# Graph attention on 8 cores: two heads alternating over the adjacency chunks, own nodes first in x, no TensorE warm-up

### What is the reference?

```python
ht = (h @ W).reshape(n_nodes, 4, 32).transpose(1, 0, 2)
src = einsum('hnd,hd->hn', ht, a[:, :32, 0])
tgt = einsum('hnd,hd->hn', ht, a[:, 32:, 0])
e = src[:, :, None] + tgt[:, None, :]
e = where(e >= 0, e, 0.01 * e)
e = where(adj_mat[None] > 0, e, -9e15)
attn = softmax(e, axis=-1)
h_prime = einsum('hnm,hmd->hnd', attn, ht)
out = layernorm(x + h_prime.transpose(1, 0, 2).reshape(n_nodes, 128))
```

### What was edited?

The order of the groups becomes: heads 0 and 1 alternate on each chunk, then head 2, then head 3. Each core's copy of x and of the adjacency columns is rotated so that the core's own nodes come first; the separate transfer of the own nodes is gone, and the host lays each x piece and each adjacency chunk out contiguously. The 36 warm-up matmuls are gone; 16 matmuls are put between the score rows and the first group. Score rows of heads 1 to 3 get PSUM banks of their own, and the projection's fills use the accumulator's banks. ScalarE sums x in two pieces instead of five, the larger (3,072 columns) after all feature copies. VectorE makes 22 comparisons of head 0 instead of 16. Xor groups go from 7 to 4. VectorE makes all conversions, as before. The last head's sums are reduced straight from PSUM and multiplied afterwards.

```diff
+X_CUTS = (0, 512, 1024, 2048, 3072, 4096)
...
-    RUNS = ((8, 8, 8, 8), (8, 8, 16), (16, 16), (16, 16))
-    run_tiles = [(h, sum(RUNS[h][:n]), sum(RUNS[h][:n + 1])) for h in range(H) for n in range(len(RUNS[h]))]
+    GROUPS = [(h, b) for b in range(G) for h in range(2)] + [(h, b) for h in range(2, H) for b in range(G)]
+    place_of = {group: g for g, group in enumerate(GROUPS)}
+    last_of = [place_of[h, G - 1] for h in range(H)]
+    below_slot = [g // 2 + g % 2 * OWN_CSLOTS for g in range(CSLOTS)]
+    run_tiles = [(h, n * 8, n * 8 + 8) for n in range(4) for h in range(2)]
+    run_tiles += [(2, n * 8, n * 8 + 8) for n in range(4)] + [(3, 0, 16), (3, 16, 32)]
     TINY = float(2.0 ** -100)
...
-    BY_XOR = ((0,), (0, 0, 0, 1, 0, 0, 0, 0), (0, 0, 0, 1), (0, 0, 0, 1, 1, 0, 1, 1))
-    BESIDES = {0: "css", 1: "sc", 2: "css", 3: "sc", 4: "css", 5: "sc", 6: "sss", 7: "ss",
-               8: "s", 9: "s", 10: "s", 11: "sr", 12: "sr", 13: "s", 14: "s", 15: "",
-               16: "s", 17: "s", 18: "s", 19: "r", 20: "sr", 21: "s", 22: "sm", 23: "d",
-               24: "sa", 25: "si", 26: "sq", 27: "yr", 28: "wr", 29: "md", 30: "ai"}
-    BY_VECTOR = tuple(range(16))
-    BEFORE_TMAX, BEFORE_TCOL, BEFORE_TDIFF = 12, 14, 16
-    ES_AT, MEAN_AT, MEAN_READ_AT = 6, 1, 9
-    BEFORE_EXP = 3
-    EARLY = {7: 1, 9: 1}
+    XOR_GROUPS = (26, 28, 30, 31)
+    BESIDES = {0: "sss", 1: "cs", 2: "ss", 3: "cs", 4: "ss", 5: "cs", 6: "ss", 7: "cs",
+               8: "ss", 9: "cs", 10: "ss", 11: "cs", 12: "ss", 13: "cs", 14: "ss", 15: "ss",
+               16: "rrs", 17: "ss", 18: "s", 19: "rs", 20: "rss", 21: "sm", 22: "sd", 23: "sa",
+               24: "si", 25: "sq", 26: "sy", 27: "rr", 28: "m", 29: "da", 30: "i"}
+    BY_VECTOR = tuple(place_of[0, n // GT] * GT + n % GT for n in range(22))
+    BEFORE_TMAX, BEFORE_TCOL, BEFORE_TDIFF = 18, 20, 22
+    ES_AT, MEAN_AT, MEAN_READ_AT = 6, 3, 9
+    SUMS = ((0, 1024), (1024, 4096))
+    SUM_AFTER = 3
     LAST_PIECES = ((0, 2), (2, 3), (3, 4))
-    WARM = 36
+    WARM, IDLE = 0, 16
...
-        xoT = sb("xoT", [P, ROWS], fp32)
...
+        xoT = xT[:, 0:ROWS]
...
-        ring = ctx.enter_context(nc.psum_tensor("ring", [P, RING, BANK], fp32))
+        srows = ctx.enter_context(nc.psum_tensor("srows", [P, H - 1, BANK], fp32))
...
-        srow = [acc[:, 2 * HEAD_BANKS - 1, 0:ROWS]] + [ring[:, i, 0:ROWS] for i in range(H - 1)]
+        fills = [acc[:, i, 0:PER * WIDE] for i in range(RING)]
+        srow = [acc[:, RING, 0:ROWS]] + [srows[:, i, 0:ROWS] for i in range(H - 1)]
...
-            sp.dma_start(xoT[:, :], x_own_t).then_inc(xo_in, 16)
             for i in range(XCH):
-                sp.dma_start(xT[:, X_CUTS[i]:X_CUTS[i + 1]], x_t[:, X_CUTS[i]:X_CUTS[i + 1]]).then_inc(x_in[i], 16)
+                sp.dma_start(xT[:, X_CUTS[i]:X_CUTS[i + 1]],
+                             x_t[F * X_CUTS[i]:F * X_CUTS[i + 1]].rearrange("(p c) -> p c", p=F)).then_inc(x_in[i], 16)
             for k in range(G):
                 if k >= ASLOTS:
                     sp.wait_ge(adj_converted, k - ASLOTS + 1)
                 sp.dma_start(adj_rows[:, k % ASLOTS, :],
-                             adj_t[:, k * GC:(k + 1) * GC]).then_inc(adj_in[k % ASLOTS], 16)
+                             adj_t[k]).then_inc(adj_in[k % ASLOTS], 16)
...
-                h, g, i = k // T, k // GT, k % GT
-                if k == own_late[0]:
+                g, i = k // GT, k % GT
+                h, b = GROUPS[g]
+                if k == first_own[h]:
+                    if h:
+                        act.wait_ge(srow_filled, h + 1)
+                    else:
+                        act.wait_ge(scores_copied, 1)
+                if k == first_late:
                     act.wait_ge(proj_filled, FILLS)
+                    act.wait_ge(srow_filled, H)
+                    act.wait_ge(s_filled, 1)
+                    act.wait_ge(x_summed, len(SUMS))
                 if g >= CSLOTS and i == 0:
                     act.wait_ge(k_ready, g - CSLOTS + 1)
-                nc.scalar.activation(below[g % CSLOTS][:, i * ROWS:(i + 1) * ROWS].bitcast(fp8), srow[h], ACT.Sign,
-                                     bias=t[:, k % T, h:h + 1], saturate=False).then_inc(below_ready, 1)
+                nc.scalar.activation(below[g % CSLOTS][:, i * ROWS:(i + 1) * ROWS].bitcast(fp8),
+                                     srow[h] if h else s_negative[:, :], ACT.Sign, bias=t[:, b * GT + i, h:h + 1],
+                                     scale=1.0 if h else -1.0, saturate=False).then_inc(below_ready, 1)
...
+            def sum_nodes(n):
+                first, end = SUMS[n]
+                for i in range(XCH):
+                    if first <= X_CUTS[i] < end:
+                        act.wait_ge(x_in[i], 16)
+                nc.scalar.activation(unread[:, first:end], xT[:, first:end], ACT.Copy,
+                                     accum_out=x_sums[:, n:n + 1]).then_inc(x_summed, 1)
...
-                for i in range(XCH):
-                    if first * P < X_CUTS[i + 1] <= end * P:
-                        act.wait_ge(x_in[i], 16)
-                        nc.scalar.activation(unread[:, X_CUTS[i]:X_CUTS[i + 1]], xT[:, X_CUTS[i]:X_CUTS[i + 1]], ACT.Copy,
-                                             accum_out=x_sums[:, i:i + 1]).then_inc(x_summed, 1)
-                if p in EARLY:
-                    act.wait_ge(scores_copied, 1)
-                    for _ in range(EARLY[p]):
-                        act.wait_ge(proj_read, own_tiles[0] // PER + 1)
-                        compare(own_tiles.pop(0))
+                if p == SUM_AFTER:
+                    sum_nodes(0)
             act.wait_ge(proj_read, FILLS)
-            for _ in range(BEFORE_EXP):
-                compare(own_tiles.pop(0))
+            sum_nodes(1)
...
-            def weigh(i):
-                after_step()
+            def sum_last(i):
                 if i < HEAD_BANKS - 1:
                     dve.wait_ge(first_summed, 1)
                 else:
                     dve.wait_ge(group_summed, ALLG)
-                first = (H - 1) % 2 * NT + i * JB
+                link_bank(i, sum_parts(H - 1, i))
+            def weigh(i):
+                after(i)
                 link_bank(i, nc.vector.tensor_tensor(
-                    weighted[:, rows[i], 0:2 * PARTS, :].rearrange("p j (z c) k -> p j z (c k)", z=2),
-                    places[:, first:first + JB, 0:2 * KP].rearrange("p j (z c) -> p j z c", z=2),
-                    es[:, H - 1, rows[i], :].unsqueeze(3).broadcast_to([P, JB, 2, KP]), ALU.mult))
-            def sum_weighted(i):
+                    joined[:, H - 1, rows[i]], joined[:, H - 1, rows[i]],
+                    es[:, H - 1, rows[i]].unsqueeze(3).broadcast_to([P, JB, 2, K]), ALU.mult))
+            def subtract(i):
                 after(i)
-                link_bank(i, nc.vector.tensor_reduce(last_head[:, rows[i], :],
-                                                     weighted[:, rows[i], :, :].rearrange("p j s k -> p j k s"), AX.X, ALU.add))
+                link_bank(i, nc.vector.tensor_tensor(last_head[:, rows[i]], joined[:, H - 1, rows[i], 1, :],
+                                                     joined[:, H - 1, rows[i], 0, :], ALU.subtract))
+            def add_mean(i):
+                after(i)
+                link_bank(i, nc.vector.tensor_tensor(
+                    last_head[:, rows[i]], last_head[:, rows[i]],
+                    meanw[:, H - 1, :].unsqueeze(1).broadcast_to([P, JB, K]), ALU.add))
...
+            sum_last(0)
             weigh(0)
-            sum_weighted(0)
+            subtract(0)
+            add_mean(0)
             add_to_rows(0)
+            sum_last(1)
+            take_stats(0)
             weigh(1)
-            take_stats(0)
-            sum_weighted(1)
             take_moments(0)
+            subtract(1)
+            add_mean(1)
+            invert_deviation(0)
             add_to_rows(1)
-            invert_deviation(0)
             take_stats(1)
+            norm(0)
...
-                if h:
-                    pe.wait_ge(proj_read, FILLS - RING + (h - 1 - FILLS) % RING + 1)
...
+            def keep_busy(count):
+                for _ in range(count):
+                    nc.tensor.matmul(acc[:, 0, 0:P], ones[:, :], ones[:, :], start=True, stop=True)
             pe.wait_ge(ones_ready, 1)
-            for _ in range(WARM):
-                nc.tensor.matmul(acc[:, 0, 0:P], ones[:, :], ones[:, :], start=True, stop=True)
+            keep_busy(WARM)
...
+            pe.wait_ge(adj_converted, 1)
+            keep_busy(IDLE)
...
+        x_turned = np.roll(x, -c * rows, axis=0)
+        adj_turned = np.roll(adj[own], -c * rows, axis=1)
+        x_t = np.concatenate([x_turned[first:end].T.ravel() for first, end in zip(X_CUTS, X_CUTS[1:])])
+        adj_t = np.ascontiguousarray(adj_turned.reshape(rows, nodes // (4 * P), 4, P).transpose(1, 3, 2, 0)).reshape(
+            nodes // (4 * P), P, 4 * rows)
```

(91 more changed lines are left out.)

28 lines of the change are left out of this document (8 added, 20 removed).

### What does the profiler show before the change?

One profiled execution on the slowest core, in us unless ns is written; L12 is line 12 of the kernel. 1 busy time (PEld: TensorE's weight loads), 2 busy tenths in 40 slices (PEclk: granted clock), 3 DMA queues, 4 the chain that ended last, 5 costly groups with the idle time before them and its releaser, 6 DMA issues.

```text
span 104.2 us, 2767 instructions; the slowest of 8 cores (100.9 to 104.2 us)
## 1 busy us (share of the span) xinstructions
PE 87.6 (84%) x1155; PEld 82.6 (79%) x1155; DVE 85.9 (82%) x161; ACT 77.9 (75%) x142; POOL 1.8 (2%) x13
## 2 busy tenths in 40 slices
PE   5983799379989798498999999999999999999200
PEld 5963799333879697498999999999999999999200
DVE  0158450199999986999999999999999999997991
ACT  4005559999999999999999999999999994000020
POOL 6000000000000000000000000000000000000000
PEclk9999859975999999999999999999999999999985
DMA  3989999997869998000000000000000000000002
GB/s 42 301 126 249 288 285 340 337 346 274 293 223 264 299 271 339 23 6 0 0 6 0 0 6 0 0 0 6 0 0 6 0 0 6 0 3 6 0 0 101
DMA packets 2604, 11.58 MB, mean 111 GB/s; under 512 B 288, under 2 KB 672, under 8 KB 1568
## 3 DMA queue, kind: packets, MB, share of 16 engines
q1 hardware_dynamic: 2304, 11.14, 35.5%
q10 hardware_dynamic: 288, 0.26, 0.7%
HBM read 11.14 MB, written 0.26 MB: 109 GB/s over the span
## 4 chain that ended last, share of the span: by engine, by line
PE 49%; DVE 19%; DMA 19%; ACT 5%; issue 4%; SPq 1%; DVEq 0%
PE acc L655 46%; DMA adj_rows<-adj_t 10%; DMA xT<-x_t 8%; DVE edges L333 5%; PE ring L633 4%; DVE own_parts L405 3%; DVE kmat L351 2%; ACT unread L271 2%; DVE own_parts L400 2%; ACT features L264 2%; DVE heads L557 2%; ACT own_below L256 1%; DVE own_below L362 1%; DVE weighted L550 1%; SPq L211 1%
## 5 line engine op out<-in xcount | busy, mean ns | idle before, releaser
L256 ACT ACTIVATE xT<-ring,features 128x512 fp8e4<-128x512 f32 x64 | 38.2, 1234 | 0.0
L655 PE MATMUL acc<-own_parts,kmat 128*128 128x198 bf16 (+1 forms) x384 | 35.3, 242 | 3.4 <-DVE kmat L351 3.4
L655 PEld LDWEIGHTS acc<-own_parts,kmat 128*128 128x128 fp8e4 x384 | 30.8, 96 | 4.5 <-DVE kmat L351 4.5
L256 ACT ACTIVATE own_below<-ring,features 128x512 fp8e4<-128x512 f32 x32 | 19.0, 1234 | 0.0
L655 PE MATMUL acc<-own_parts,edges 128*128 128x99 bf16 x304 | 17.0, 207 | 0.0
L655 PEld LDWEIGHTS acc<-own_parts,edges 128*128 128x128 fp8e4 x304 | 15.6, 96 | 0.7 <-DVE own_parts L405 0.5
L405 DVE TENSOR_TENSOR own_parts<-own_parts 128x528 f32<-128x528 f32 (+1 forms) x18 | 16.0, 886 | 0.2
L264 ACT COPY features<-ring 128x396 f32<-128x396 f32 (+1 forms) x11 | 5.1, 481 | 8.6 <-PE ring L633 8.6
L633 PEld LDWEIGHTS ring<-wx,xT 128*128 128x128 f32 x64 | 9.1, 224 | 2.9 <-DMA xT<-x_t 2.4
L351 DVE SCALAR_TENSOR_TENSOR kmat<-xT,edges 128x512 uint32<-128x512 uint32 (+2 forms) x18 | 11.2, 621 | 0.0
L633 PE MATMUL ring<-wx,xT 128*128 128x132 f32 x64 | 9.3, 313 | 2.2 <-DMA xT<-x_t 2.2
(11 more groups left out here) (75 smaller groups left out, 77.9 us busy)
## 6 DMA issues: line engine op xcount, KB each, us to landing
adj_rows<-adj_t SPq DMA_DIRECT2D x8, 1024.0 KB, 12.4
xT<-x_t SPq DMA_DIRECT2D x3, 512.0 KB, 9.4
xT<-x_t SPq DMA_DIRECT2D x2, 256.0 KB, 4.2
xoT<-x_own_t SPq DMA_DIRECT2D x1, 256.0 KB, 3.6
y<-x_own SPq DMA_DIRECT2D x1, 256.0 KB, 9.9
wts<-weights ACTq DMA_DIRECT2D x1, 129.0 KB, 3.8
out<-y ACTq DMA_DIRECT2D x1, 128.0 KB, 1.8
out<-y SPq DMA_DIRECT2D x1, 128.0 KB, 1.7
```

What stands on the lines that cost most here:

```text
L256: nc.scalar.activation(below[g % CSLOTS][:, i * ROWS:(i + 1) * ROWS].bitcast(fp8), srow[h], ACT.Sign, bias=t[:, k % T, h:h + 1], saturate= ...
L655: return nc.tensor.matmul(sums(h, j)[:, of], masks[:, cols].bitcast(fp8), parts16[h % VSLOTS][:, b * GT + i, 1::2][:, of], start=b == 0 an ...
```

### How long did it take before?

| what | before |
|---|---|
| median of 3 runs | 106.14 us (105.23 to 106.92) |
| profiled execution | 105.98 us |
| span of its slowest core | 104.2 us (cores 100.9 to 104.2) |
| TensorE busy | 87.6 us, 84% |
| VectorE busy | 85.9 us, 82% |
| ScalarE busy | 77.9 us, 75% |
| read from HBM | 11.14 MB |
| granted TensorE clock, mean | 0.95 |

### What happened to the run time?

Run time went down by 4.2%.

The changed kernel took 101.35 us (median of 4 runs, 101.24 to 101.58) against 106.09 us (4 runs, 105.23 to 106.92) on the same chip: ratio 0.958, 95% interval 0.952 to 0.964, or 4.7 us faster.

A forecast was written before the change was run, and what follows sets the result against it. Bounds: a chain from x through projection and copies to about 20 us, then TensorE from 48 to 95.6 us, VectorE and ScalarE nearly full. 106.1 - 1.5 - 0.8 - 0.7 = 103.1 us, range 101.0 to 105.8.

The forecast's parts named there:

- -1.5 us at the start: Up to VectorE's first mask: net of earlier copies and transfer, less colder projections and delayed exponentials, -1.5 us.
- -0.8 us in the middle: First mask to last head: net of the vanished stall, late-read sums and wider matmuls, about -0.8 us.
- -0.7 us in the tail: Last head: shorter reduction and three short operations per bank, -0.5 us each, of which about -0.7 us shows.
- between the projection's end and the maximum over the features: Start: the last copy follows the projection at once, taking out about 1.6 of 2.0 us.
- 1 us for the transfer: Start: dropping the separate own-node transfer (256 KB) saves perhaps 1 us.
- colder projections: Start: projections at a colder clock give back about 1 us.
- The other give-back: Start: ScalarE's long sum of 3,072 columns delays the exponentials by about 0.5 us.
- The stall of TensorE: Before 48 us: waiting for an adjacency chunk goes, as two heads use each chunk; at most -3 us.
- The wider matmuls of three groups: Middle: three fewer xor groups cost TensorE about 1.8 us at 63 ns a matmul.
- The late reading of head 0's sums: Middle: head 0's sums are read just before head 2, with VectorE's load nearly equal to TensorE's; +1 us.
- the short operations: Last head: three, with a 560 ns reduction, replace a 567 ns multiplication and 942 ns reduction; -0.5 us per bank.
- The way to the other side: Without warm-up, projection at the lower clock, features 4 us late, kernel 108 us; slower by over 2% given 0.09.

### Why was the prediction right in direction and range, and where its steps missed?

The forecast was 103.1 us with a range of 101.0 to 105.8 us; 101.35 us was measured. The direction held, and the measured time lies in the range, near its lower end: 4.7 us were won where 3.0 us had been forecast. Its sum of -1.5 us at the start (until VectorE's first mask), -0.8 us in the middle (from there to the last head) and -0.7 us in the tail became -2.2, -2.3 and +0.15 us on the slowest core of each kernel. Two of these three figures did not follow from the prediction's own terms: those of the start add up to -1.1 us (1.6 and 1 us won, 1 and 0.5 us given back), and those of the middle to -0.2 us (at most 3 us won, 1 and 1.8 us given back). By its own terms the forecast would have been 104.1 us; that 103.1 us came nearer to the measured time is luck.

**The main cause** is two parts of like size. The start: VectorE's first mask comes at 22.75 us instead of 25.41 us (mean of eight cores), because ScalarE copies the features without comparisons and most sums in between (1.6 us of it), and because the projection ends earlier (1.0 us): x comes sooner, and TensorE no longer gets ahead of x and loses its clock. Putting the old load of x, the warm-up and the sums back into the changed kernel cost 1.8 us; taking only ScalarE's two early comparisons out of the kernel before won 1.1 us. The middle: two heads use each chunk of the adjacency, so TensorE no longer waits early and has room for the wider matmuls of three groups, for which VectorE, which sets the pace, makes three exclusive ors less. With the heads taken one after the other again and seven xor groups, the changed kernel lost 1.4 us. These sum to 4.3 of the 4.7 us; each of the three has an interval of 0.6 to 1.1 us either way, so that nothing is left over that the runs could show. How the 1.8 us divide among their three parts stays open: put back alone, the old load gave 101.36 us in the one time that counts, the five sums gave 101.93 and 102.51 us, and the warm-up gave 0.956 of the kernel before, against 0.958 without it; the load and the warm-up together cost 1.3 us.

**The start, predicted -1.5 us, mis-sized by its give-backs.** The prediction took 1.6 us out between the projection's end and the maximum over the features, and 1.61 us it was (2.17 to 0.56 us, means of the cores); but it gave no part of this to the two early comparisons, which account for 1.1 us. It took 1 us for the transfer and gave 1 us back for colder projections, so no gain in the projection's end, which came 1.04 us earlier (17.53 to 16.49 us). The give-back was set too high: with the warm-up put back the first mask came 0.6 us earlier on average. The other give-back, 0.5 us for the sum of 3,072 columns ahead of the exponentials, was nothing: from the maximum to the first mask it is 5.7 us in both kernels, as VectorE's comparisons and conversion fill that time. The kernel before paid for being warm on its slow cores. There TensorE finished eight tiles by 8.7 to 8.9 us, waited 2.2 to 2.45 us for x and was then granted half the clock. Its core 0, by stretch (TensorE busy, granted clock, DMA):

```profile
9.00:11.00 2.00, 0.01 (x1) 0.95 1.01 322
11.00:13.00 2.00, 2.00 (x9) 0.50 1.07 274
13.00:15.00 2.00, 2.00 (x14) 0.69 0.95 303
```

Four cores of that run (0, 2, 5, 6) did this and had their first masks at 26.1 to 26.6 us; two cores on which the warm-up had not held (4 and 7) projected slowly without a pause and had them at 24.3 to 24.4 us. The other two (1 and 3) were warm, waited 1.5 and 1.2 us, kept their clock through the projection and had them at 25.2 and 24.0 us: being warm hurt only where the wait was long. The changed kernel has no such wait in its projection. The Trainium skill, "TensorE: Matmul & The Clock Gate", section "What's actually happening", says that the throttled clock is the default and activity releases it. The traces agree: behind a wait of 2.33 us this core was granted 0.50 of its clock in 11 to 13 us, and the loss fell on the work behind the wait.

**The middle, predicted -0.8 us, right about the stall and low in size.** All times here run from the first mask to the last head's second bank, means of the cores. The stall of TensorE was set at no more than 3 us: with four xor groups, alternating the heads instead of taking them one after the other is worth 3.0 us (72.51 to 69.48 us). The wider matmuls of three groups, set at +1.8 us, cost TensorE 2.12 us (47.43 to 49.55 us for 752 matmuls, head by head). The late reading of head 0's sums, set at +1 us, cost 0.47 us, TensorE's idle time at 60.00 us, just ahead of head 2, and this was the term set too high. The net is -1.0 us against head by head with seven xor groups, and -1.4 us against the kernel before (70.88 us), more on the cores where a chunk of the adjacency came late.

What the prediction did not see is that these terms are no sum. Head by head with seven xor groups both engines are full: TensorE, which lost 3.5 us to waits early, runs without a break to the end, and VectorE idles 1.0 us between its first and its last mask. Saving VectorE work is worthless there: three exclusive ors less made the middle 2.0 us longer (70.48 to 72.51 us), with VectorE idle for 4.2 us. Alternating, TensorE has that time, VectorE sets the pace, and the same three exclusive ors less made it 1.7 us shorter (71.18 to 69.48 us). Alternation alone, with seven xor groups, cost 0.7 us; VectorE makes 39 splitting steps in it from the first mask on where head by head it makes 30, which is the likely reason and was not tried apart. The order opened the room, and the move of work filled it. The Trainium skill, "Perfetto Trace Analysis", section "Optimization Strategy", says that where the most-contended engine changes over time, interleaving the regimes may help; the runs agree, with the condition that work is then moved off the engine that sets the pace. ScalarE is busy in all of 42 to 82 us in both alternating kernels, and with seven xor groups the chain of waits even runs through its comparisons up to 82 us; but its last comparison ends 61.06 us behind the first mask in both, so the 1.7 us are not ScalarE's. Whether ScalarE is the next limit was not tried.

**The tail, predicted -0.7 us, measured +0.15 us.** The prediction gave the short operations too little: it had one long reduction and one multiplication give way to a shorter reduction and three short operations, and each short one starts 0.26 to 0.33 us behind the other. The first bank took 1.81 us from its first operation to its addition to the rows before, and 1.67 us after: a reduction, a multiplication, a subtraction and an addition start 0.61, 0.33, 0.26 and 0.26 us apart, 1.46 us in all, where two long operations had taken 1.61 us with the gap behind them. So the first bank won 0.14 us where 0.5 us had been forecast, and the second 0.07 us (1.84 to 1.77 us). Then 0.36 us were lost, from the second bank's addition to the last normalization (1.70 to 2.06 us): the change also put the first bank's normalization ahead of the second bank's moments, and VectorE, which did not wait there in the kernel before, waited 0.36 us for ScalarE to finish rstd. The prediction had no term for this order; no run puts it back.

**The way to the other side**, half the clock for the whole projection and features 4 us late, did not come: without warm-up the first score row took 2.08 us instead of 1.12 us, and the projection still ended 1.04 us earlier.

### What carries over to other kernels?

Where three engines are nearly full, test an order and a division of work together: alternating the heads alone cost 0.7 us, three exclusive ors less alone cost 2.0 us, and both together won 1.0 us, so an experiment on either alone gives the wrong sign. Keep work that is only early out of a chain that others wait for: two comparisons between the copies cost 1.1 us, although ScalarE did no less work without them. A launch on eight cores ends with its slowest, so look at what differs between the cores; in the kernel before, half of them ran into a wait and a halved clock.

### What did the runs show of the hardware?

- In the changed kernel with the 36 warm-up matmuls put back, they left TensorE fast on three cores and slow on five (first score row 1.12 or 2.08 us), in one execution, with the row of the granted clock at 1.00 for both. That row does not show the difference in the first microseconds; a matmul's duration does. The Trainium skill, "TensorE: Matmul & The Clock Gate", section "What's actually happening", gives the two levels as 1.2 and 2.4 GHz, and the ratio of 1.86 between the two durations is near theirs.
- Reaching x early with a warm array is no gain by itself: a wait of 1.9 to 2.45 us in the projection was followed by about 3 us at or near half the clock (four cores of the kernel before, two of the changed kernel with x's old load and the warm-up), and the projection's last 48 matmuls took 7.3 to 7.6 us there, instead of the 5.9 us of a core of the latter run that kept its clock after a wait of 1.68 us.
